# Second row's MLP and down product ahead of the first attention scores, gate and V tiles in other PSUM banks, mixed scores in another order

## The chip, the cores and the metric

The kernel runs on the 8 cores of one Trainium2 chip. Every core runs the same program on its own 2 of the 16 batch rows, and no core talks to another. The metric is the device time of the slowest core in microseconds (us): 49.84 us is the median of 3 runs of the kernel before (49.68 to 49.84). One core has a matrix engine (TensorE, PE in the rows; its weight loads are PEld), VectorE (DVE), ScalarE (ACT), GpSimd (POOL), SyncE (SP), which only starts transfers here, and 16 DMA engines.

## The reference

Per batch row (128 tokens of 128 features), with a condition vector `cond` for each row, four blocks follow each other:

```
# block 0: gated MLP with an 8-bit activation and a ternary down weight
h  = x * (cond @ norm_w.T + 1) * rsqrt(mean(x*x) + 1e-6)
val, gate = split(h @ up_w.T)                 # 512 each
h  = val * gelu(gate)
y  = act_quant(h) @ weight_quant(down_w).T    # round(h*127/max|h|), ternary weight
x1 = y + x
# block 1: transformer block, 16 heads of 8, modulated by cond
t  = silu(cond @ W_t1.T + b_t1) @ W_t2.T + b_t2
g1, b1, g2, b2, a1, a2 = split(silu(t + fside) @ W_c.T + b_c)
h  = layernorm(x1) * g1 + b1
q, k, v = split(h @ W_qkv.T + b_qkv)
x2 = x1 + a1 * (softmax(q k.T / sqrt(8)) v @ W_o.T + b_o)
x3 = x2 + a2 * (gelu_tanh((layernorm(x2)*g2 + b2) @ W_f1.T + b_f1) @ W_f2.T + b_f2)
# block 2: conditional norm
o  = (layernorm(x3) * weight + bias + tanh(cond @ lin_w.T + lin_b)) * weight + bias
# block 3: adapter whose weights are made from cond
Wd_b, Wu_b = Wd + 0.1*(cond @ Wdd.T + bdd), Wu + 0.1*(cond @ Wdu.T + bdu)
out = o + relu(o @ Wd_b.T + bd) @ Wu_b.T + bu
```

## The kernel before

Each engine has its own program, written out by hand, and runs it in that order; semaphores are the only ties between them (`wait_ge` waits for a count). There is no planner: the order of the code is the order on the engine. The two batch rows of a core are called row 0 and row 1 here (`b` in the code); most steps exist once for each, and the code interleaves them. PSUM is eight banks: four per row, BA, BB, BC, BD, in tensors `banks0` and `banks1`. A bank serves many purposes one after another, so the order of the work is also set by when a bank is read out.

The steps that matter here, with the name in the code and the line of its instruction before the change:

- `up` (L375): one of the two 128x512 products of block 0, gate (`j` = 1) or value (`j` = 0), into banks BB and BA. `gelu` (ACT, L652) reads the gate, `hidden` (DVE, L791) multiplies value and gate, `largest` (L797), `step` and `inverse_step` make the quantization factor, ACT (L673, row 0) or DVE (L936, row 1) writes the rounded `hq`, `turned_hidden` turns it on PE (L397) and ACT copies it out (L657), `ternary_down` (PE, L404) is the down product and `first_residual` (DVE, L858) makes x1.
- `stats` (L843), `moments` (L848), `root` on POOL (L277) and `normed` (L852) are the layer norm on DVE; `turned_norm` (PE, L430) turns it, ACT (L688) applies g1 and b1 and writes `h1T`.
- `keys_in` (L435), `queries_in` (L438) and `values_in` (L443, L444) are the three projections; `keys` on DVE (L866) writes the masked keys `kTm`, ACT writes `qT` (L694) and `v_pad` (L700).
- `plain_scores` (PE, L457): scores with the query in the partitions, one 32-row strip `j` of the matrix engine for each bank, used only for the maxima (`maxima`, DVE, L873). `first_part` and `second_part` (L881, L885) split the maxima in two bf16 parts, `turned_maxima` (PE, L463, all 128 rows of the engine) turns them, `maxima_turned` (DVE, L890) copies them to `maxT`. `turned_scores` (PE, L471) are the scores with the key in the partitions, in the same banks, `less_maxima` (L479) subtracts the maxima by a product, and `exps` (ACT, L710) takes two banks at a time. `values` (L492) are the sums and the products with V.
- `gates` (L411, ACT copy L731) makes the rows a1 and a2; `adapter` (L423) makes the adapter's weights in four steps of eight instructions each; `spread` (L540) spreads three bias rows over the partitions; L547 and L557 are products of the condition path.

PE's fp32 products appear as two instructions each in the rows (two passes), in the instruction order below as one.

## Time and profile before

| | before |
|---|---|
| median of 3 runs | 49.84 us |
| profiled execution, whole | 49.85 us |
| its slowest core (core 5), first to last instruction | 47.8 us |
| the eight cores | 46.8 to 47.8 us |
| PE busy | 41.6 us (87%) |
| DVE, ACT, POOL busy | 26.3, 22.2, 18.6 us |
| TensorE clock granted | 1.000 of full speed on core 5 |
| DMA | 7.14 MB |

The profile is one execution, taken on the slowest core. The span counts from the first to the last instruction of the program; 2.0 us of the time lie outside of it. "Busy" of PE counts pipelined matmuls with modelled ends, so it is no measure of useful work. What matters is the chain of waits that ends last.

### The profile page before, as it was taken

The numbers are of one execution on the slowest core, as the hardware profiler recorded it, in microseconds if no ns is written. First come the engines' busy times: TensorE is split into PE (matmuls) and PEld (weight loads), VectorE is DVE, ScalarE is ACT, GpSimd is POOL, SyncE is SP. The second block draws the span as 40 slices with busy tenths as digits, with TensorE's granted clock in tenths as the row PEclk, the third lists the DMA queues.
The fourth block names the chain that finished last, engine by engine and source line by source line (L and its number), as shares of the span: only waits on it lengthen the run. The fifth ranks groups of instructions, "written<-read, shape, count | busy, mean of one in ns | idle before, by whom it ended". The sixth has DMA issues, their size and how long they took to land.

```text
span 47.8 us, 1194 instructions; the slowest of 8 cores (46.8 to 47.8 us)
## 1 busy us (share of the span) xinstructions
PE 41.6 (87%) x453; PEld 27.1 (57%) x453; DVE 26.3 (55%) x81; ACT 22.2 (46%) x50; POOL 18.6 (39%) x44
## 2 busy tenths in 40 slices
PE   3999998699798899959998999999999999987800
PEld 1327422556455764514897789587485985563700
DVE  2931500799389899999829930949941142430310
ACT  0096005835997580306509705993258093333300
POOL 3304891030060390054799578884040040046000
PEclk9999999999999999999999999999999999999997
DMA  0495699999999999999671000000000000030011
GB/s 0 101 296 80 240 281 348 297 303 316 295 343 306 307 322 355 357 350 316 247 230 33 6 14 0 0 0 14 0 0 0 7 0 0 6 104 0 0 55 55
DMA packets 2791, 7.14 MB, mean 150 GB/s; under 512 B 449, under 2 KB 1505, under 8 KB 2274
## 3 DMA queue, kind: packets, MB, share of 16 engines
q1 hardware_dynamic: 2496, 6.93, 47.1%
q10 hardware_dynamic: 290, 0.14, 1.2%
q8 instruction: 3, 0.05, 0.4%
q14 instruction: 2, 0.02, 0.1%
HBM read 6.68 MB, written 0.13 MB: 143 GB/s over the span
## 4 chain that ended last, share of the span: by engine, by line
PE 43%; DMA 14%; DVE 10%; ACT 10%; issue 8%; POOL 6%; SPq 3%; POOLq 0%; DVEq 0%
DMA wdown<-downT_dram 14%; PE banks L423 6%; PE banks L492 5%; PE banks L520 5%; PE banks L471 5%; ACT probs L710 4%; PE banks L509 4%; PE banks L430 3%; POOL rstd L277 2%; DVE xn L852 2%; DVE rden L895 2%; PE banks L375 2%; PE banks L504 2%; POOL a_row L285 2%; PE banks L479 2%
## 5 line engine op out<-in xcount | busy, mean ns | idle before, releaser
L277 POOL TENSOR_TENSOR rstd<-mv,neghalf 128x1 f32<-128x1 f32 x6 | 3.3, 553 | 10.8 <-DVE mv L848 10.8
L873 DVE TENSOR_REDUCE nmax<-banks 128x4 f32<-128x512 f32 x8 | 5.1, 678 | 1.1 <-PE banks L457 1.1
L710 ACT ACTIVATE probs<-banks 128x1024 f32<-128x1024 f32 x4 | 4.0, 1023 | 3.4 <-PE banks L479 3.4
L375 PE MATMUL banks<-wup,hT 128*128 128x512 f32 x8 | 4.4, 630 | 0.2 <-DMA wup<-valT_dram 0.2
L471 PE MATMUL banks<-qT,kTm 32*128 32x128 f32 x64 | 3.9, 285 | 0.0
L358 PE MATMUL banks<-const-bfloat16-1.0 128*128 128x512 bf16 x7 | 3.1, 627 | 0.8 <-PEq L1037 0.8
L471 PEld LDWEIGHTS banks<-qT,kTm 32*128 32x128 f32 x64 | 3.4, 185 | 0.5 <-ACT probs L710 0.3
L457 PE MATMUL banks<-kTm,qT 32*128 32x512 f32 x16 | 3.6, 635 | 0.0
L843 DVE BATCH_NORM_STATS2 st<-banks 128x6 f32<-128x128 f32 x4 | 1.2, 298 | 4.3 <-PE banks L520 3.7
L791 DVE SCALAR_TENSOR_TENSOR hid<-banks,rinv,gate 128x512 f32<-128x512 f32 x2 | 1.5, 750 | 3.2 <-PE banks L375 3.1
L716 ACT ACTIVATE g2T<-banks,cpk 128x128 f32<-128x128 f32 x8 | 2.3, 369 | 2.0 <-PE banks L509 2.0
L306 POOL TENSOR_TENSOR wf_s<-wc,a_row 128x512 f32<-128x512 f32 x2 | 2.5, 1269 | 0.9 <-DVE mparts L885 0.9
L492 PE MATMUL banks<-probs,ones_pad 128*32 128x128 f32 x64 | 2.6, 278 | 0.3 <-ACT probs L710 0.2
L652 ACT ACTIVATE gate<-banks,rinv 128x512 f32<-128x512 f32 x2 | 1.4, 684 | 3.0 <-PE banks L375 3.0
L852 DVE TENSOR_SCALAR xn<-banks,mv,rstd 128x128 f32<-128x128 f32 x4 | 1.6, 407 | 2.0 <-POOL rstd L277 2.0
L895 DVE RECIPROCAL rden<-banks 128x128 f32<-128x128 f32 x2 | 1.9, 957 | 1.3 <-PE banks L492 1.3
L430 PE MATMUL banks<-ident,xn 128*128 128x128 f32 x6 | 1.9, 309 | 0.8 <-DVE xn L852 0.7
L353 PE MATMUL banks<-sel,identb 128*128 128x512 bf16 x6 | 2.5, 506 | 0.0
L266 POOL TENSOR_SCALAR z<-z 128x2 f32<-128x2 f32 x2 | 0.4, 192 | 5.3 <-ACT z L678 2.8
L520 PEld LDWEIGHTS banks<-wf_s,g2T 128*128 128x128 f32 x16 | 1.9, 191 | 0.8 <-issue 0.8
L285 POOL TENSOR_TENSOR a_row<-a_raw,rowb 128x256 f32<-128x256 f32 x2 | 1.5, 750 | 2.3 <-ACT a_raw L731 1.8
L423 PE MATMUL banks<-wdu,hl 128*32 128x256 f32 x32 | 2.3, 388 | 0.0
(143 smaller groups left out, 97.9 us busy)
## 6 DMA issues: line engine op xcount, KB each, us to landing
wdd<-wdd_dram SPq DMA_DIRECT2D x2, 1024.0 KB, 11.4
wdu<-wdu_dram SPq DMA_DIRECT2D x2, 1024.0 KB, 17.3
wb<-wb_dram SPq DMA_DIRECT2D x1, 576.0 KB, 7.2
wc<-wc_dram SPq DMA_DIRECT2D x1, 576.0 KB, 14.2
wup<-gateT_dram SPq DMA_DIRECT2D x1, 256.0 KB, 2.9
wup<-valT_dram SPq DMA_DIRECT2D x1, 256.0 KB, 5.7
wdown<-downT_dram SPq DMA_DIRECT2D x1, 256.0 KB, 6.5
wa<-wa_dram SPq DMA_DIRECT2D x1, 256.0 KB, 19.1
```

Source lines behind the costliest of these rows:

```text
L277: pool.tensor_tensor(rstd[:, n, b:b + 1], mv[:, n, b, 1:2], neghalf[:, 0:1], ALU.pow).then_inc(s[f"rstd{k}_ready"], 1)
L358: pe.matmul(bank(0, BD, NC * P), one[:, 0:P], one, start=True, stop=True)
L375: pe.matmul(bank(b, j, FF), hT[:, b, :], wup[:, j * FF:(j + 1) * FF], start=True, stop=True).then_inc(s["u_done"], 1)
L423: mm = pe.matmul(dst[j * STRIP:(j + 1) * STRIP, :], hl[:, o:o + STRIP], w[:, i, j, :], start=(i == 0), stop=(i == GI - 1))
L430: pe.transpose(bank(b, i), xn[:, n, b, :], ident[:, :]).then_inc(s[done], 1)
L457: pe.matmul(bank(b, j, NC * P), qT[strip(j), b, :], kTm[strip(j), b].rearrange("p c k -> p (c k)"), start=True, stop=True).then_inc(s["s_d ...
L471: pe.matmul(bank(b, j, P, c * P), kTm[strip(j), b, c, :], qT[strip(j), b, :], start=(c == 0), stop=False)
L492: mm = pe.matmul(pb[b][c * STRIP:(c + 1) * STRIP, (BA, BB)[den], 0:P], w, probs[:, b, slot, c * P:(c + 1) * P], start=(slot == 0), stop=(s ...
L520: mm = pe.matmul(bank(b, BC), g2T[:, b, c, :], wf2_s[:, b, c, :], start=False, stop=(c == NF - 1))
L710: act.activation(probs[:, b, js, :], pb[b][:, js, :], ACT.Exp, scale=SM_SCALE).then_inc(s["probs_ready"], 1)
L873: dve.tensor_reduce(nmax[:, b, j], pb[b][:, j, :].rearrange("p (c k) -> p c k", k=P), AX_X, ALU.max, negate=True).then_inc(s["max_ready"], 1)
L895: dve.reciprocal(rden[:, b, :], bank(b, BB)).then_inc(s["rden_ready"], 1)
```

## The change

1. PE: row 1's gate product moves ahead of the sum of the down weight (L388), and its value product right behind it. Before, the value product stood behind row 0's down product.
2. ACT: `gelu(1)` moves ahead of `turned_hidden(0)`; the table load for exp moves ahead of the copy of the bias rows. DVE: `hidden(1)` moves ahead of row 0's first residual, `largest(1)` ahead of row 0's norm, and `keys(0)` behind row 1's quantization.
3. PE: `turned_hidden(1)` moves ahead of `keys_in(0)`, `ternary_down(1)` ahead of `plain_scores(0)`; `gates(0)` stands directly behind row 0's turned norm. The gate tiles lie in `banks0` BB and `banks1` BB instead of BB and BD of `banks1`, and row 1's V in BB instead of BD.
4. PE: the adapter's steps stand as two, one and one instead of three and one. DVE: `keys(1)` moves ahead of `maxima(0, 3)`, and two small conditional vectors go to the end of the stage. The four small writes of `hl` become one, with a mask `strip_of` made at the start.
5. PE: `turned_maxima(0)` moves from ahead of the mixed scores to behind `plain_scores(1)` of strips 2 and 3, and two of the turned scores of strip 3 come ahead of the product that subtracts the maxima.

The core of the diff:

```diff
         def gate_bank(b):
...
-            return bank(1, (BB, BD)[b], 2 * D)
+            return bank(1 - b, BB, 2 * D)
+
+        def values_bank(b):
+
+            return bank(b, (BD, BB)[b])
...
             mm.then_inc(s["vec1_done"], 1)
-            pe.wait_ge(s["hT_ready"], 2)
+            up(1, 1)
             pe.wait_ge(s["dsum_ready"], 1)
...
                       ).then_inc(s["dtot_done"], 1)
-            up(1, 1)
+            up(1, 0)
...
             def gates(b):
...
-                pe.wait_ge(s["cvec_ready"], 1)
+                pe.wait_ge(s["gate_ready"], S - b)
                 pe.matmul(gate_bank(b), z2[:, 3, b:b + 1].broadcast_to([P, P]), wb[:, W_C + 4 * D:W_C + 6 * D],
...
             def values_in(b):
...
-                pe.wait_ge(s[("rowb_ready", "turns_ready")[b]], 1)
-                pe.matmul(bank(b, BD), h1T[:, b, :], wb[:, W_V:W_V + D], start=True, stop=False)
-                pe.matmul(bank(b, BD), ident[:, 0:1].broadcast_to([P, P]), rows[:, R_BV:R_BV + D],
+                pe.wait_ge(s[("rowb_ready", "araw_ready")[b]], (1, S)[b])
+                pe.matmul(values_bank(b), h1T[:, b, :], wb[:, W_V:W_V + D], start=True, stop=False)
+                pe.matmul(values_bank(b), ident[:, 0:1].broadcast_to([P, P]), rows[:, R_BV:R_BV + D],
                           start=False, stop=True).then_inc(s["v_done"], 1)
...
                 for j in js:
-                    if j == BD:
+                    if j == (BD, BB)[b]:
                         pe.wait_ge(s["v_ready"], b + 1)
+                    if j == (BB, BD)[b]:
+                        pe.wait_ge(s[("araw_ready", "turns_ready")[b]], 1)
                     pe.matmul(bank(b, j, NC * P), qT[strip(j), b, :],
...
             pe.matmul(cb[:, 0:S], wt2[:, :], z1[:, 3, :], start=True, stop=True).then_inc(s["vec2_done"], 1)
+            turned_hidden(0)
             spread(0)
-            turned_hidden(0)
+            ternary_down(0)
             spread(1)
-            ternary_down(0)
-            up(1, 0)
...
             mm.then_inc(s["cvec_done"], 1)
+            gates(1)
             turned_norm(0, 0, BC, "xn1_ready", "xn1T_done")
-            gates(1)
+            gates(0)
+            turned_hidden(1)
             keys_in(0)
...
             values_in(0)
-            turned_hidden(1)
+            ternary_down(1)
             plain_scores(0, range(NJ))
-            ternary_down(1)
-            gates(0)
-            pe.wait_ge(s["araw_ready"], 1)
-            pe.wait_ge(s["hl_ready"], 2)
-            adapter(0, range(0, 3))
+            pe.wait_ge(s["cvec_ready"], 1)
+            pe.wait_ge(s["hl_ready"], 1)
+            adapter(0, range(0, 2))
             turned_norm(0, 1, BC, "xn1_ready", "xn1T_done")
-            adapter(0, range(3, GI))
+            adapter(0, range(2, 3))
             keys_in(1)
             queries_in(1)
+            adapter(0, range(3, GI))
             values_in(1)
-            turned_maxima(0)
-            pe.wait_ge(s["araw_ready"], S)
             turned_scores(0, range(0, JH), range(0, 2))
...
             turned_scores(0, range(0, JH), range(3, NC))
+            turned_maxima(0)
+            turned_scores(0, range(NJ - 1, NJ), range(0, 2))
             less_maxima(0, 0)
-            turned_scores(0, range(JH, NJ), range(0, 1))
+            pe.wait_ge(s["maxT_ready"], 1)
+            turned_scores(0, range(JH, NJ - 1), range(0, 1))
             plain_scores(1, range(0, 1))
-            turned_scores(0, range(JH, NJ), range(1, 2))
+            turned_scores(0, range(JH, NJ - 1), range(1, 2))
             plain_scores(1, range(1, 2))
...
                            ).then_inc(s["hq_ready"], 1)
+            gelu(1)
             turned_hidden(0)
-            gelu(1)
             act.wait_ge(s["z2_ready"], 1)
             act.activation(z2[:, 1, :], z2[:, 0, :], ACT.Tanh, scale=0.5).then_inc(s["th2_ready"], 1)
+
+            act.activation(warm[:, :], neghalf[:, 0:1], ACT.Exp)
             act.wait_ge(s["spread_done"], 2)
             act.copy(rowb[:, :], bank(0, BD, 4 * D)).then_inc(s["rowb_ready"], 1)
-
-            act.activation(warm[:, :], neghalf[:, 0:1], ACT.Exp)
...
                 act.copy(v_pad[:, b, 0:NH * STRIP].rearrange("p (h e) -> p h e", e=STRIP)[:, :, VZ:STRIP],
-                         bank(b, BD).rearrange("p (h e) -> p h e", e=DH)).then_inc(s["v_ready"], 1)
+                         values_bank(b).rearrange("p (h e) -> p h e", e=DH)).then_inc(s["v_ready"], 1)
...
             gates(1)
+            turned_hidden(1)
             queries(0)
             placed_values(0)
-            turned_hidden(1)
             gates(0)
             normed(1, G1, BC, "xn1T_done", h1T, "h1T_ready")
+            queries(1)
             adapter_turns(0)
-            queries(1)
             placed_values(1)
...
                               mybir.AxisListType.XY, ALU.add).then_inc(s["mask_ready"], 1)
+            dve.tensor_reduce(strip_of[:, :], ident[:, :].rearrange("p (j r) -> p j r", r=STRIP), AX_X, ALU.add
+                              ).then_inc(s["strip_ready"], 1)
             dve.tensor_reduce(sel_col[:, :], ident[:, :].rearrange("p (j r) -> p j r", r=STRIP)[:, :, 0:NPART * NC]
...
+            hidden(1)
             first_residual(0)
...
             moments(0, 0)
-
-            hidden(1)
+            largest(1)
             normed(0, x1[:, 0, :], 0)
...
                               vec(V_BC, 4).unsqueeze(2).broadcast_to([P, 4, S]), ALU.add).then_inc(s["cvec_ready"], 1)
-            largest(1)
             step(1)
...
                               ).then_inc(s["hq_ready"], 1)
-            keys(0)
             out_step(1)
             dve.wait_ge(s["ld_cpk"], 16)
-            for q in range(GD):
-                r = slice(CD * q, CD * (q + 1))
-                h = dve.tensor_scalar(hl[r, WIN + S * q:WIN + S * (q + 1)], cpk[r, V_COND:V_COND + S], 0.1, None,
-                                      ALU.mult)
-                if q >= GD - 2:
-                    h.then_inc(s["hl_ready"], 1)
-            maxima(0, 0)
+            dve.wait_ge(s["strip_ready"], 1)
+            dve.scalar_tensor_tensor(out=hl[:, WIN:WIN + S * GD].rearrange("p (q b) -> p q b", b=S),
+                                     in0=vec(V_COND, S).unsqueeze(1).broadcast_to([P, GD, S]), scalar=0.1,
+                                     in1=strip_of[:, :].unsqueeze(2).broadcast_to([P, GD, S]),
+                                     op0=ALU.mult, op1=ALU.mult).then_inc(s["hl_ready"], 1)
+            keys(0)
             first_residual(1)
...
             stats(0, x1[:, 1, :], 1)
+            moments(0, 1)
+            maxima(0, 0)
+            normed(0, x1[:, 1, :], 1)
+            maxima(0, 1)
+            maxima(0, 2)
+            keys(1)
+            maxima(0, 3)
+            first_part(0)
+            second_part(0)
+            maxima_turned(0)
+            for j in (2, 3, 0, 1):
+                maxima(1, j)
+            first_part(1)
+            second_part(1)
+            maxima_turned(1)
             dve.tensor_scalar(w2[:, :], vec(V_L2W), vec(V_L2W), None, ALU.mult).then_inc(s["w2_ready"], 1)
...
                               ).then_inc(s["c2_part"], 1)
-            moments(0, 1)
-            maxima(0, 1)
-            normed(0, x1[:, 1, :], 1)
-            maxima(0, 2)
-            maxima(0, 3)
-            first_part(0)
-            second_part(0)
-            keys(1)
-            maxima_turned(0)
-            for j in (2, 3, 0, 1):
-                maxima(1, j)
             dve.wait_ge(s["c2_part"], 1)
...
             dve.tensor_scalar(c2[:, 1, :], c2[:, 0, :], vec(V_L2B), None, ALU.add).then_inc(s["c2_ready"], 1)
-            first_part(1)
-            second_part(1)
-            maxima_turned(1)
```

How PE's order changes at the first place, from the end of row 0's projections (`banks0`) to row 1's projections (`banks1`). Before:

```order
L444 MATMUL banks0<-rows,ident 128x128
L397 MATMUL banks1<-ident16,hq 128x128 x4
L457 MATMUL banks0<-kTm,qT 128x512 x4
L404 MATMUL banks1<-down16,hqT 128x128 x4
L411 MATMUL banks1<-wb,z2 128x256
L423 MATMUL banks1<-wdd,hl 32x256 x12
L430 MATMUL banks1<-ident,xn 128x128
L423 MATMUL banks1<-wdd,hl 32x256 x4
L435 MATMUL banks1<-h1T,wb 128x128
```

And in the changed kernel, where the lines are L402 for `turned_hidden`, L409 for `ternary_down`, L416 for `gates`, L464 for `plain_scores`, L428 for `adapter` and L440 for `keys_in`:

```order
L416 MATMUL banks1<-wb,z2 128x256
L402 MATMUL banks1<-ident16,hq 128x128 x4
L440 MATMUL banks0<-h1T,wb 128x128
L443 MATMUL banks0<-h1T,wb 128x128
L448 MATMUL banks0<-wb,h1T 128x128
L449 MATMUL banks0<-rows,ident 128x128
L409 MATMUL banks1<-down16,hqT 128x128 x4
L464 MATMUL banks0<-kTm,qT 128x512 x4
L428 MATMUL banks1<-wdd,hl 32x256 x8
L435 MATMUL banks1<-ident,xn 128x128
L428 MATMUL banks1<-wdd,hl 32x256 x4
L440 MATMUL banks1<-h1T,wb 128x128
```

Row 1's turned hidden tile, its down product and the second gate product now stand ahead of row 0's scores, and two adapter steps instead of three ahead of row 1's turned norm.

The second place on PE is the mixed stretch of row 0's turned scores and row 1's plain scores. Before:

```order
L463 MATMUL banks0<-identb,mparts 128x128
L471 MATMUL banks0<-qT,kTm 128x128 x4
L457 MATMUL banks1<-kTm,qT 128x512
L471 MATMUL banks0<-qT,kTm 128x128 x2
L457 MATMUL banks1<-kTm,qT 128x512
L471 MATMUL banks0<-qT,kTm 128x128 x2
L479 MATMUL banks0<-maxT,sel 128x128 x8
```

And in the changed kernel (L478 the turned scores, L464 the plain ones, L470 the turned maxima, L486 the subtraction):

```order
L478 MATMUL banks0<-qT,kTm 128x128 x4
L464 MATMUL banks1<-kTm,qT 128x512
L478 MATMUL banks0<-qT,kTm 128x128 x2
L464 MATMUL banks1<-kTm,qT 128x512
L478 MATMUL banks0<-qT,kTm 128x128 x2
L470 MATMUL banks0<-identb,mparts 128x128
L478 MATMUL banks0<-qT,kTm 128x128 x2
L486 MATMUL banks0<-maxT,sel 128x128 x8
```

The turned maxima moved from the head of the stretch into its middle, directly ahead of the subtraction that needs them.

On DVE, the norm of row 1 and the maxima of row 0, in the changed kernel (L868 x1, L883 maxima, L862 norm, L876 keys, L895 second part of the maxima):

```order
L868 SCALAR_TENSOR_TENSOR x1<-banks1,osc,x 128x128
L853 BN_STATS st<-x1 128x6
L858 BN_AGGR mv<-st 128x2
L883 TENSOR_REDUCE nmax<-banks0 128x4
L862 TENSOR_SCALAR xn<-x1,mv,rstd 128x128
L883 TENSOR_REDUCE nmax<-banks0 128x4 x2
L876 SCALAR_TENSOR_TENSOR kTm<-banks1,cpk,mask 128x512
L883 TENSOR_REDUCE nmax<-banks0 128x4
```

Before, the first maxima stood ahead of x1 of row 1, the second ahead of the norm, and the keys of row 1 behind all four maxima of row 0 and their two parts.

## Rows read from the trace of the kernel before

**Rows 1.** Chain of waits of core 5: start us, us, what.

```profile
20.86 0.36 DVE xn L852
...
25.12 1.03 ACT probs L710
...
26.28 1.08 PE banks L492 x32
...
27.51 0.73 PE banks L471 x13
...
36.42 0.57 PE banks L423 x8
...
39.20 1.00 PE banks L423 x16
```

**Rows 2.** Timeline of PE, early: start, us, line, tiles, form, idle before.

```profile
9.18 0.35 PE L388 MATMUL banks<-wmean,ones 128*128 128x1 f32 x2 [0.20 <-ACT down_abs L663]
9.40 1.10 PE L375 MATMUL banks<-wup,hT 128*128 128x512 f32 x2
10.34 0.28 PE L547 MATMUL banks<-z,wt 128*128 128x2 f32 x2
...
12.41 0.38 PE L404 MATMUL banks<-down,hqT 128*128 128x128 f16 x4 [0.29 <-ACT hqT L657]
...
14.88 0.33 PE L430 MATMUL banks<-ident,xn 128*128 128x128 f32 x1 [0.22 <-DVE xn L852]
15.05 0.60 PE L411 MATMUL banks<-wb,z 128*128 128x256 f32 x2
```

**Rows 3.** Timeline of DVE, the steps of row 1 and the keys.

```profile
12.83 0.35 DVE L858 SCALAR_TENSOR_TENSOR x<-banks,osc,x 128x128 f32<-128x128 f32 x1 [0.72 <-PE banks L404]
...
13.81 0.75 DVE L791 SCALAR_TENSOR_TENSOR hid<-banks,rinv,gate 128x512 f32<-128x512 f32 x1
...
15.91 0.49 DVE L936 TENSOR_SCALAR hq<-hid,qs 128x512 f16<-128x512 f32 x1
16.42 0.75 DVE L866 SCALAR_TENSOR_TENSOR kTm<-banks,cpk,mask 128x512 f32<-128x512 f32 x1
...
18.38 0.69 DVE L873 TENSOR_REDUCE nmax<-banks 128x4 f32<-128x512 f32 x1
19.10 0.35 DVE L858 SCALAR_TENSOR_TENSOR x<-banks,osc,x 128x128 f32<-128x128 f32 x1
```

**Rows 4.** Timeline of PE from the first plain scores to row 1's keys.

```profile
17.22 1.29 PE L457 MATMUL banks<-kTm,qT 32*128 32x512 f32 x8
18.44 0.40 PE L404 MATMUL banks<-down,hqT 128*128 128x128 f16 x4
18.68 0.65 PE L411 MATMUL banks<-wb,z 128*128 128x256 f32 x2
...
21.26 0.33 PE L430 MATMUL banks<-ident,xn 128*128 128x128 f32 x1 [0.50 <-DVE xn L852]
...
22.23 0.46 PE L435 MATMUL banks<-h1T,wb 128*128 128x128 f32 x2
```

**Rows 5.** Timeline of PE, the mixed stretch of scores.

```profile
23.35 0.49 PE L471 MATMUL banks<-qT,kTm 32*128 32x128 f32 x4
...
24.37 0.59 PE L457 MATMUL banks<-kTm,qT 32*128 32x512 f32 x1
24.40 0.33 PE L479 MATMUL banks<-maxT,sel 32*128 32x128 bf16 x6
...
25.62 0.45 PE L479 MATMUL banks<-maxT,sel 32*128 32x128 bf16 x5
```

**Rows 6.** Timeline of PE and DVE, row 1's turned maxima inside its turned scores.

```profile
27.51 0.73 PE L471 MATMUL banks<-qT,kTm 32*128 32x128 f32 x16
28.17 0.23 PE L463 MATMUL banks<-identb,mparts 128*128 128x128 bf16 x1
...
28.44 0.23 DVE L890 COPY maxT<-banks 128x128 bf16<-128x128 bf16 x1 [0.77 <-PE banks L463]
```

More of the change, by code:

```diff
@@ L83, in build_program @@
         sel_col = sb("sel_col", [P, NC])
+        strip_of = sb("strip_of", [P, NJ])
         mask = sb("mask", [P, NC])
@@ L171, in build_program @@
             const_ready rows_zero spread_done rowb_ready ones_ready eps_ready ident_ready ident16_ready pads_ready ones_pad_ready hl_zero hl_ready
-            sel_part sel_ready scale0_done vec1_done scale0_ready hT_ready ms_ready mse_ready rinv_ready
+            strip_ready sel_part sel_ready scale0_done vec1_done scale0_ready hT_ready ms_ready mse_ready rinv_ready
             z1_ready th1_ready s1_part s1_ready vec2_done z2_ready th2_ready s2_part s2_ready cvec_done cvec_ready
```

## The prediction, made before the changed kernel was run

> **What bounds the kernel now.** I read four views. The chain of waits comes first: the reader is to see that in the stretch the change touches it runs from the norm of row 1 (DVE at 20.86), through PE, to the first exponentials at 25.12, to the value products at 26.28 and to row 1's turned scores at 27.51 [rows 1]. From there to the end the change moves nothing but two small DVE operations, so what the kernel gains or loses is how far the point "27.51" moves. Then PE's timeline: PE is busy nearly all the time, but not with what is needed next. It stands 0.50 us before row 1's turned norm at 21.26, because the norm came late, and 0.29 and 0.22 us before row 0's down product and turned norm [rows 2, 4]. Then DVE's timeline shows why the norm is late: x1 of row 1 is made at 19.10, right behind the down product at 18.44, and that stands behind the plain scores of row 0 at 17.22, though its input, `hq`, started at 15.91 and took 0.49 [rows 3, 4]. Last the mixed stretch of scores [rows 5] and the one place where the trace shows a full-width transpose between 32-row products [rows 6].
>
> **Part 1, row 1's MLP earlier.** The gate product of row 1 stood at 9.40, behind a product that waited for ScalarE until 9.18 [rows 2]. Without that wait it starts about 8.95 and ends by 10.05; the small product (0.35) then ends near 10.3, and DVE takes its sum up only after the quantization factor of row 0, about then, so nothing is lost. The value product (again about 0.95 of PE from start to start, 9.40 to 10.34 in the rows' spacing) ends at about 11.2, ahead of the wait for `hq` of row 0. The GELU of row 1 falls on ScalarE in the time in which PE turns `hq` of row 0; at most it delays row 0's down product at 12.41 [rows 2] by 0.1. On DVE `hidden(1)` (0.75) then starts at 12.0 instead of 13.81 and fits ahead of x1 of row 0 at 12.83 [rows 3], a wait before; row 0's norm is kept. `largest(1)` fits into the wait for POOL. So `hq` of row 1 starts at about 15.15 to 15.2 instead of 15.91, 0.75 earlier. The extra mask at the start and the one write in place of four to `hl` lie off the path and I cost them at nothing; the four writes stood between the keys and the first maximum.
>
> **Part 2, up to row 0's plain scores.** PE turns norm 0 at 14.88 as before. `gates(0)` (0.60) [rows 2] fits behind it, until 15.6; `turned_hidden(1)` starts at 15.7 as `hq` is ready, and the keys of row 0 follow 0.25 later, at 15.95 instead of about 15.85. The masked keys started at 16.42 only because DVE was busy with `hq` until then [rows 3]; now they can start at 16.4 as the product ends. So they are ready at the same time, and the plain scores start at 17.22 as before [rows 4]. The down product of row 1 fits ahead of them (0.24 from start to start, 18.44 to 18.68), and ScalarE has the hidden tile out by about 16.75. I take 0; the bounds are -0.1 and +0.7, the latter if `hq` gains nothing and the turned hidden tile at 16.45 holds the keys.
>
> **Part 3, row 1's norm and keys.** The down product ends at 17.3, x1 of row 1 starts at about 17.35 instead of 19.10. From x1 to the norm the rows show 1.76 (19.10 to 20.86) with one maximum and two small operations between [rows 1, 3]; with one maximum of 0.69 still between, the norm starts by 19.1 and is out by 19.45. PE's order now bounds: plain scores from 17.22 to 18.44, two adapter steps 1.00 [rows 1], turned norm at 19.45. From there to the keys of row 1 the rows show 0.97 (21.26 to 22.23), in which one adapter step lies; so keys at 20.4 instead of 22.23, 1.8 earlier. From the keys to the first turned scores it was 1.12 (22.23 to 23.35) [rows 4, 5], and one adapter step of 0.57 [rows 1] now stands in it: 20.4 + 1.12 + 0.57 = 22.1. The stretch starts 1.25 earlier. On DVE row 1's keys (0.75) now stand ahead of the last maximum: product out at 20.9, keys to 21.65, maximum to 22.3, the two parts to 22.7. That is about as late as before, but PE asks for it only at 23.6.
>
> **Part 4, the mixed stretch.** Before: 23.35 to 25.09, 1.74. The rows say what ended it. The subtracting products started from 24.40 and took 0.33, so they were over at 24.75, yet the exponentials started at 25.12. Ahead of them in PE's order stands the second pass of row 1's plain scores of strip 3, from 24.37 for 0.59, until 24.96 [rows 1, 5]: products are told done in order. Now the turned maxima stand between these and need all rows of the engine. Rows 6 price that: the transpose starts 0.07 before the modelled end of what ran (27.51 + 0.73 against 28.17), and so does not overlap with the strips; DVE starts the copy 0.27 later and takes 0.23, and some 0.05 pass until PE goes on. So in the new stretch: 24.96 - 23.35 - 0.07 = 1.54 until the transpose, 0.27 + 0.28 until the subtraction starts, 0.40 for its eight products: 2.49, 0.75 more than before. Bounds: if strips ran on beside the transpose, only what stood ahead of it counts and the stretch keeps 1.74; if the subtraction cannot start as the copy ends, 3.0.
> The Trainium skill, "TensorEngine Tiling (Array Packing)", Key Properties, says that changing the tiling mode drains the engine. By that rule the move is against the change, since the transpose stood before at a place where the mode changed anyway; rows 6 agree with it. By the rule the stretch is the 2.49 above, and without it 1.74.
> The first exponentials start at 22.1 + 2.49 + 0.03 = 24.62 instead of 25.12, and end at 25.65. The second half: from the first subtraction (24.40) to the last product's end (25.62 + 0.45 = 26.07) it was 1.67 [rows 5]. It now starts at 22.1 + 2.09 = 24.19 and holds less by two small products: 25.86. That is behind the first exponentials, so the second ones start at 25.9 and end at 26.9. The value products start at 25.9 too, and from their start to row 1's turned scores it was 1.23 (26.28 to 27.51) [rows 1]: 27.13 instead of 27.51, **0.38 earlier**, of which the exponentials would allow 0.47. Row 1's maxima on DVE are over at about 26.8, in time.
>
> **Sum.** 0 + 1.25 - 0.75, less 0.12 at the second half: 0.4. POOL would cap it only at over 1 us, since its scaled weights wait for row 1's maxima, which also come earlier. The profiled execution took 49.85, as the median of 49.84 does: 49.85 - 0.4 = **49.45 us**. About 0.5% (0.25 us) is what can be told from no change.
>
> **Rivals.**
> 1. The transpose does not drain what counts, or overlaps: the stretch keeps 1.74, the exponentials start at 23.9 and the second half at 25.0; DVE's parts of the maxima (22.7, then the copy, 23.25) allow it. Gain about 1.1: 48.75 us. For it: in rows 5 strips do overlap; against: rows 6.
> 2. The gain in front is eaten. `hq` of row 1 comes 0.35 late (a GELU that waits, DVE that is held at x1 of row 0), the keys of row 0 behind it as well, and PE's stretch starts at 22.45: no change, 49.8. For it: PE's queue is now behind a wait for `hq` that stood later before; against: each of the moved pieces has a wait to lie in.
> 3. Slower: row strips do not overlap in the second half. Row 1's plain scores of strips 0 and 1 stand behind the subtraction with few products between. If strip 1 runs only as strip 0 is through, the second half is longer by one score product (two passes, about 0.8) and ends at 26.7; the exponentials end at 27.75 and row 1's turned scores start at 27.9: +0.4, 50.25 us. It decides from 0.5 us more in that half. Against it: the eight passes of the plain scores at 17.22 took 1.29 in all while one takes 0.59 [rows 4, 5], so strips overlap.
>
> **Chances.** Forecast 0.55 (own range 49.15 to 49.65), rival 1 0.12, rival 2 0.22, rival 3 0.11. Faster by over 0.5%: 0.71 (most of the forecast, rival 1 and a little of rival 2); within: 0.19; slower: 0.10. The range for 8 in 10 takes in rival 1's price nearly and no change: 48.8 to 49.9.
>
> **What would show it.** `hq` of row 1 at 15.2 and the plain scores at 17.2 show parts 1 and 2; the keys of row 1 at 20.4 and turned scores at 22.1 show part 3. In part 4 the transpose should start 1.5 us into the stretch and the exponentials at 24.6, with ScalarE idle for some 0.2 us between the first two. PE's wait at 21.26 should be gone and a new one stand ahead of the subtraction, for the copy of the maxima. Wrong: plain scores after 17.6, a transpose less than 1.2 us into the stretch, or a chain that runs over POOL's weights.

## The result, and the profile of the changed kernel

The changed kernel took 49.48 us (median of 7 runs, 49.25 to 49.78) against 49.93 us for the kernel before (7 runs, 49.68 to 50.26): a ratio of 0.989, 95% interval 0.985 to 0.993. That is 0.45 us less. Forecast were 49.45 us and 0.4 us less. In some executions of any kernel here some cores are granted a lower clock or the time is over 1.5% above the kernel's fastest; every ratio below is formed without these. The profiled execution took 49.45 us; its slowest core is core 1 with a span of 47.4 us (47.3 in the head of its page), where core 5 before had 47.8. The page of the profile after, its head and its first part:

```profile
span 47.3 us, 1192 instructions; the slowest of 8 cores (46.7 to 47.4 us)
PE 41.5 (88%) x453; PEld 26.9 (57%) x453; DVE 26.5 (56%) x79; ACT 22.1 (47%) x50; POOL 18.6 (39%) x44
```

Busy times are those of before; only the order is another. The chain of waits of core 1 after (start us, us, what), against [rows 1]:

```profile
11.14 0.67 ACT gate L660
...
20.50 0.46 PE banks L440 x2
...
27.07 0.73 PE banks L478 x16
...
38.75 1.00 PE banks L428 x16
```

The norm of row 1 (DVE, 20.86 in [rows 1]) is gone from the chain. Two step sizes are to be seen: row 1's turned scores start 0.44 earlier (27.07 for 27.51), and the last adapter step 0.45 earlier (38.75 for 39.20). Nothing was given back behind the stretch.

Core 1 here started its first products about 0.05 later than core 5 did before. Where kernels are compared below, times are therefore moved by one constant for each core, so that the quantization factor of row 0 (DVE, at about 10.3) stands at the same time in all; aligned so, 27.56 became 27.07. The slowest core flatters this a little: in the kernel before, aligned, the same step starts at 27.43 to 27.46 on cores 0 to 4 and at 27.56 on cores 5 to 7, while after the change it starts at 27.07 on all eight. So the gain there is 0.36 to 0.49 us, according to the core; why three cores were later is not shown.

PE's timeline after (start, us, line, tiles, form, idle before), from row 1's turned hidden tile to the value products:

```profile
15.72 0.40 PE L402 MATMUL banks<-ident,hq 128*128 128x128 f16 x4
...
17.32 1.28 PE L464 MATMUL banks<-kTm,qT 32*128 32x512 f32 x8
...
19.53 0.33 PE L435 MATMUL banks<-ident,xn 128*128 128x128 f32 x1
...
20.50 0.46 PE L440 MATMUL banks<-h1T,wb 128*128 128x128 f32 x2
20.79 0.39 PE L443 MATMUL banks<-h1T,wb 128*128 128x128 f32 x2
21.11 0.64 PE L428 MATMUL banks<-wdd,hl 128*32 128x256 f32 x8
21.68 0.49 PE L448 MATMUL banks<-wb,h1T 128*128 128x128 f32 x2
22.00 0.39 PE L449 MATMUL banks<-rows,ident 128*128 128x128 f32 x2
22.32 0.38 PE L478 MATMUL banks<-qT,kTm 32*128 32x128 f32 x2
22.35 0.69 PE L464 MATMUL banks<-kTm,qT 32*128 32x512 f32 x1
...
23.19 0.59 PE L464 MATMUL banks<-kTm,qT 32*128 32x512 f32 x1
...
23.71 0.23 PE L470 MATMUL banks<-identb,mparts 128*128 128x128 bf16 x1
23.87 0.59 PE L478 MATMUL banks<-qT,kTm 32*128 32x128 f32 x3
24.26 0.23 PE L486 MATMUL banks<-maxT,sel 32*128 32x128 bf16 x2
...
25.29 0.44 PE L486 MATMUL banks<-maxT,sel 32*128 32x128 bf16 x7
25.86 0.64 PE L499 MATMUL banks<-probs,ones_pad 128*32 128x128 f32 x16
```

The wait of 0.50 ahead of the turned norm [rows 4] is gone. The new cost lies in the mixed stretch: the transpose (L470) stands 0.52 behind the start of the last strip product, and the subtraction (L486) 0.55 behind the transpose. DVE's timeline after, for the same steps:

```profile
12.07 0.74 DVE L801 SCALAR_TENSOR_TENSOR hid<-banks,rinv,gate 128x512 f32<-128x512 f32 x1
...
15.18 0.49 DVE L945 TENSOR_SCALAR hq<-hid,qs 128x512 f16<-128x512 f32 x1
...
17.33 0.35 DVE L868 SCALAR_TENSOR_TENSOR x<-banks,osc,x 128x128 f32<-128x128 f32 x1
...
21.50 0.75 DVE L876 SCALAR_TENSOR_TENSOR kTm<-banks,cpk,mask 128x512 f32<-128x512 f32 x1 [0.88 <-PE banks L440]
...
23.09 0.17 DVE L895 TENSOR_TENSOR mparts<-nmax,mparts 128x16 bf16<-128x16 f32 x1
23.98 0.22 DVE L900 COPY maxT<-banks 128x128 bf16<-128x128 bf16 x1 [0.71 <-PE banks L470]
```

`hidden(1)`, `hq` and x1 of row 1 stand where the forecast put them (12.0, 15.15 to 15.2, 17.35). ScalarE's timeline after, the exponentials of row 0:

```profile
24.70 1.02 ACT L718 ACTIVATE probs<-banks 128x1024 f32<-128x1024 f32 x1 [1.95 <-PE banks L486]
25.92 1.02 ACT L718 ACTIVATE probs<-banks 128x1024 f32<-128x1024 f32 x1 [0.20 <-PE banks L486]
```

### The profile page after: what moved, and what is told of

Its sections match the earlier page's. It is cut to its first block, busy times and chain, and to the rows that moved or that the text cites. A ratio compares the mean times of both kernels' runs of the same rounds, so it can differ in the third digit from the quotient of the medians.

```text
span 47.3 us, 1192 instructions; the slowest of 8 cores (46.7 to 47.4 us)
## 1 busy us (share of the span) xinstructions
PE 41.5 (88%) x453; PEld 26.9 (57%) x453; DVE 26.5 (56%) x79; ACT 22.1 (47%) x50; POOL 18.6 (39%) x44
## 3 DMA queue, kind: packets, MB, share of 16 engines
q1 hardware_dynamic: 2496, 6.93, 49.4%
## 4 chain that ended last, share of the span: by engine, by line
PE 51%; DVE 14%; DMA 12%; ACT 8%; issue 5%; POOL 2%; SPq 2%; DVEq 0%
DMA wup<-valT_dram 12%; PE banks L428 9%; PE banks L478 7%; PE banks L527 5%; ACT probs L718 4%; PE banks L464 4%; PE banks L516 4%; PE banks L499 3%; POOL rstd L282 2%; PE banks L380 2%; DVE rden L905 2%; PE banks L435 2%; PE banks L511 2%; DVE xn L862 2%; DVE hid L801 2%
## 5 line engine op out<-in xcount | busy, mean ns | idle before, releaser
L883 DVE TENSOR_REDUCE nmax<-banks 128x4 f32<-128x512 f32 x8 | 5.2, 683 | 0.5 <-PE banks L464 0.5
L478 PE MATMUL banks<-qT,kTm 32*128 32x128 f32 x64 | 4.2, 290 | 0.1
L464 PE MATMUL banks<-kTm,qT 32*128 32x512 f32 x16 | 3.9, 636 | 0.0
L478 PEld LDWEIGHTS banks<-qT,kTm 32*128 32x128 f32 x64 | 3.5, 185 | 0.6 <-ACT probs L718 0.4
L862 DVE TENSOR_SCALAR xn<-banks,mv,rstd 128x128 f32<-128x128 f32 x4 | 1.6, 408 | 2.0 <-POOL rstd L282 2.0
L876 DVE SCALAR_TENSOR_TENSOR kTm<-banks,cpk,mask 128x512 f32<-128x512 f32 x2 | 1.5, 750 | 1.5 <-PE banks L440 1.5
L428 PE MATMUL banks<-wdd,hl 128*32 128x256 f32 x32 | 2.3, 388 | 0.0
L428 PE MATMUL banks<-wdu,hl 128*32 128x256 f32 x32 | 2.3, 388 | 0.0
L696 ACT ACTIVATE h1T<-banks,cvec 128x128 f32<-128x128 f32 x2 | 0.9, 458 | 3.0 <-PE banks L435 3.0
```

The lines of the kernel that those rows point to most:

```text
L428: mm = pe.matmul(dst[j * STRIP:(j + 1) * STRIP, :], hl[:, o:o + STRIP], w[:, i, j, :], start=(i == 0), stop=(i == GI - 1))
L464: pe.matmul(bank(b, j, NC * P), qT[strip(j), b, :], kTm[strip(j), b].rearrange("p c k -> p (c k)"), start=True, stop=True).then_inc(s["s_d ...
L478: pe.matmul(bank(b, j, P, c * P), kTm[strip(j), b, c, :], qT[strip(j), b, :], start=(c == 0), stop=False)
L862: dve.tensor_scalar(xn[:, n, b, :], src, mv[:, n, b, 0:1], rstd[:, n, b:b + 1], ALU.subtract, ALU.mult).then_inc(s[f"xn{n + 1}_ready"], 1)
L883: dve.tensor_reduce(nmax[:, b, j], pb[b][:, j, :].rearrange("p (c k) -> p c k", k=P), AX_X, ALU.max, negate=True).then_inc(s["max_ready"], 1)
```

## The experiments

The theory after the result: the change is made of two parts of opposite sign. The front (parts 1 to 3 of the prediction) is worth about 1.1 to 1.2 us, and the new mixed order (its part 4) costs about 0.7 of it, mainly because a full-width transpose waits until the 32-row products ahead of it are through (here called the drain). The rivals: the mixed order is right now that the front is early (the old one would wait for the maxima), or the front gains little. The base of each diff is named; a diff shows its core.

**The mixed order of before in the changed kernel.** Base: the kernel after.

```diff
+turned_maxima(0)
 turned_scores(0, range(0, JH), range(0, 2))
 ...
-turned_maxima(0)
-turned_scores(0, range(NJ - 1, NJ), range(0, 2))
 less_maxima(0, 0)
-pe.wait_ge(s["maxT_ready"], 1)
```

> The changed kernel, but the mixed scores in the order of the kernel before (turned maxima at their head). Theory A (the front gains 1.2 us at the start of the stretch, the new order gives 0.65 back, but the old order can't be used as long as the keys of row 1 stand ahead of the last maximum on VectorE): the parts of the maxima are ready at 23.3, PE waits for them until then instead of starting at 22.3, the first exponentials start at 25.1 to 25.3 and the kernel takes about 49.9 us. Rival B (the new order itself costs, whatever VectorE does): exponentials at 24.1, about 48.9 us. Rival C (the order of the stretch makes no difference, since products of different strips overlap anyway): 49.5 us, exponentials at 24.7.

Ratio 0.992 (0.987 to 0.997), within the noise the same as that of the whole change (0.989). The time behind the ratio, 49.4 to 49.8 us, is less than the 49.9 expected. Its PE timeline, in the times of its core 0 (1.14 earlier than aligned, clock 1.000), has the price:

```profile
22.17 0.23 PE L470 MATMUL banks<-identb,mparts 128*128 128x128 bf16 x1 [0.91 <-DVE mparts L893]
```

The drain is gone, but PE now waits 0.91 us for the parts of the maxima, since the changed kernel has DVE make row 1's keys ahead of the last maximum. Aligned, the first exponentials start at 25.09, as expected, and 0.39 later than in the changed kernel; row 1's turned scores start at 27.29, 0.22 later. So the old order needs DVE's old order too.

**The mixed order and DVE's order of before.** Base: the kernel above, on DVE:

```diff
-keys(1)
 maxima(0, 3)
 first_part(0)
 second_part(0)
+keys(1)
 maxima_turned(0)
```

> The changed kernel with the mixed scores in the order of before and, on VectorE, the keys of row 1 behind the four maxima and their two parts again. Theory A: the parts are ready by 21.8, PE turns them at 22.3 without a wait, the stretch takes 1.75 us again, the first exponentials start at 24.2 to 24.3, row 1's turned scores at 26.5 to 26.7, and the kernel takes 49.0 us, 0.4 to 0.5 less than the changed kernel. Rival C: 49.5 us. Rival D (the keys of row 1, now ready at 22.55, hold row 1's plain scores and with them the maxima of row 1): 49.5 to 49.9 us, with PE waiting for VectorE at row 1's turned scores.

48.88 against 50.07 us, ratio 0.976 (0.973 to 0.980): 1.2 us less than before, and about 0.7 less than the changed kernel. PE's timeline, in the times of its core 3 (0.22 later than aligned):

```profile
22.45 0.22 PE L470 MATMUL banks<-identb,mparts 128*128 128x128 bf16 x1
22.60 0.38 PE L478 MATMUL banks<-qT,kTm 32*128 32x128 f32 x2
...
23.47 0.59 PE L464 MATMUL banks<-kTm,qT 32*128 32x512 f32 x1
...
23.59 0.22 PE L486 MATMUL banks<-maxT,sel 32*128 32x128 bf16 x2
```

There is no idle time ahead of the transpose, and the subtraction starts 0.12 behind the last strip product, where the changed kernel needs 1.07 (23.19 to 24.26). ScalarE's timeline of the same core shows the two exponentials back to back, in one row of two:

```profile
24.22 2.03 ACT L716 ACTIVATE probs<-banks 128x1024 f32<-128x1024 f32 x2 [1.25 <-PE banks L486]
```

**The new mixed order alone.** Base: the kernel before.

```diff
-turned_maxima(0)
 pe.wait_ge(s["araw_ready"], S)
 ...
+turned_maxima(0)
+turned_scores(0, range(NJ - 1, NJ), range(0, 2))
 less_maxima(0, 0)
+pe.wait_ge(s["maxT_ready"], 1)
```

> The kernel before, with the new order of the mixed scores alone. Theory A: the stretch starts at 23.3 as before and takes 2.35 to 2.5 us instead of 1.75, the first exponentials start at 25.7 to 25.8 instead of 25.1 and the kernel is 0.5 to 0.65 us slower than before: 50.4 us. Rival C: no change, 49.9 us. Rival E (the new order gains by itself, as more products lie beside the copy of the maxima): 49.6 us or less.

50.91 against 50.07 us, ratio 1.017 (1.014 to 1.020): slower by 0.84 us, more than the 0.5 to 0.65 expected. ScalarE's timeline, in the times of its core 0 (0.61 earlier than aligned):

```profile
25.30 1.02 ACT L712 ACTIVATE probs<-banks 128x1024 f32<-128x1024 f32 x1 [2.15 <-PE banks L479]
```

Aligned, the first exponentials start at 25.91 against 25.17 before, +0.74, where part 4 had worked out 0.75. Row 1's turned scores lose some more: they start at 28.32 to 28.37, against 27.43 to 27.56 before. With that the four corners are there:

| | order of before in the mixed stretch | new order |
|---|---|---|
| front of before | 1 | 1.017 |
| new front | 0.976 | 0.989 |

**DVE's order of before under the new mixed order.** Base: the kernel after, with the same DVE edit as above and nothing else.

> The changed kernel with only VectorE's order of before (keys of row 1 behind the four maxima of row 0 and their parts), the mixed scores in the new order. Theory A (the transpose of the new order waits for the strips and not for the maxima): no change against the changed kernel, 49.3 to 49.5 us, the transpose still 1.4 to 1.5 us into the stretch though its input is ready before the stretch. Rival I (the late parts of the maxima set the transpose): it starts earlier and the kernel gains 0.3 us or more.

49.58 against 50.07 us, ratio 0.990 (0.984 to 0.995). Aligned, the transpose, the subtraction and both exponentials stand at 23.71, 24.26, 24.70 and 25.92, as in the changed kernel. The parts of the maxima are earlier and nobody takes them up: the transpose stands behind the strips. With this kernel in the last corner (0.990 in place of 0.989) DVE's order is that of before in all four, and the table's lower row shows the mixed order alone. DVE's new order costs nothing beside the new mixed order and a wait of 0.91 us beside the old one, so the 0.7 us come back only when both are put back. Within the new front only `hidden(1)` and one adapter step were tested by themselves (below); how the rest of its gain divides among parts 1 to 3 and the single write of `hl` is open.

**The price of width.** Base: the 48.88 us kernel. One extra transpose of all 128 rows, of which nobody uses the result, in the middle of the strips:

```diff
 turned_scores(0, range(0, JH), range(3, NC))
+pe.wait_ge(s["maxT_ready"], 1)
+pe.transpose(maxima_bank(), identb[:, :], identb[:, :])
 less_maxima(0, 0)
```

> The kernel of e2 (front of the changed kernel, old order of the mixed scores, keys of row 1 behind the parts) plus one more full-width bf16 transpose of the identity, whose result nobody reads, at the place where the changed kernel has its turned maxima (behind row 1's plain scores of strip 3 and the last turned scores of strips 0 and 1, ahead of the subtraction). Theory A (a full-width product waits until all strips are through): it starts about 1.4 to 1.55 us into the stretch, the subtraction starts at 24.0 to 24.1 instead of 23.37, the first exponentials 0.35 to 0.5 us and row 1's turned scores 0.4 to 0.7 us later than in e2: 49.4 us. Rival G (it runs beside the strips, and the new order's price is the trip of the maxima through VectorE alone): under 0.1 us, 48.9 us.

And at the same place with the same wait one 32-row product, of which nobody uses the result either:

```diff
+pe.matmul(bank(0, BC), identb[strip(2), :], sel[strip(2), 0, :], start=True, stop=True)
```

> As e5, but the extra product has the form of its neighbours: 32 rows (strip 2), bf16, 128x128. Theory A: it costs its own 0.05 us or nothing, 48.9 us, and so the price in e5 is the width. Rival H (any product more at this place costs as much, since strip 2 is the one that ends last): same time as e5, 49.2 us or more.

49.44 us (ratio 0.988, 0.980 to 0.997) with the wide one and 48.87 (0.975, 0.970 to 0.981) with the narrow one, on the same chip; the two intervals overlap at the edge, and the traces tell the kernels apart. PE's timeline with the wide one:

```profile
22.50 0.38 PE L478 MATMUL banks<-qT,kTm 32*128 32x128 f32 x2
...
23.37 0.59 PE L464 MATMUL banks<-kTm,qT 32*128 32x512 f32 x1
...
23.89 0.23 PE L591 MATMUL banks<-identb 128*128 128x128 bf16 x1
24.05 0.23 PE L486 MATMUL banks<-maxT,sel 32*128 32x128 bf16 x2
```

With the narrow one:

```profile
22.48 0.38 PE L478 MATMUL banks<-qT,kTm 32*128 32x128 f32 x2
...
23.35 0.59 PE L464 MATMUL banks<-kTm,qT 32*128 32x512 f32 x1
...
23.47 0.21 PE L591 MATMUL banks<-sel,identb 32*128 32x128 bf16 x1
23.47 0.22 PE L486 MATMUL banks<-maxT,sel 32*128 32x128 bf16 x2
```

From the stretch's start the subtraction comes 1.55 later with the wide one (22.50 to 24.05) and 0.99 with the narrow one (22.48 to 23.47), as without either (22.60 to 23.59). Neither one more 32-row instruction nor the wait costs anything; the wide one costs 0.56 us. (It is a transpose and the narrow one is a product; a wide product was not run.) It starts 1.39 into the stretch, exactly as L470 does after the change (22.32 to 23.71). The rule of the Trainium skill that part 4 named ("TensorEngine Tiling (Array Packing)", Key Properties: a change of the tiling mode drains the engine) agrees with these two numbers.

The drain is the larger share of the new order's price, and not all of it. From the stretch's start the subtraction comes 0.99 us later with both orders of before, 1.55 with the extra transpose, and 1.94 in the changed kernel (22.32 to 24.26): 0.56 for the drain and 0.39 for the trip of the maxima through DVE, which the extra transpose does not make. Aligned, row 1's turned scores start at 26.19, 26.70 to 26.89 (by core) and 27.07 in these three kernels.

**Row 1's hidden tile late.** Base: the kernel after; on DVE `hidden(1)` goes back behind row 0's norm.

```diff
-hidden(1)
 first_residual(0)
 ...
 moments(0, 0)
-largest(1)
+hidden(1)
 normed(0, x1[:, 0, :], 0)
 ...
+largest(1)
 step(1)
```

> The changed kernel, but on VectorE the product of value and gate of row 1 and its maximum stand where they stood before (behind the statistics of row 0, and behind the condition vector). Theory A (part 2 of the prediction: the rounded tile of row 1 must be ready at 15.7, PE now waits for it ahead of row 0's keys): the rounded tile starts at 15.9, PE turns it at 16.45 instead of 15.7, all later steps come 0.6 to 0.75 later, 50.1 us. Rival F (there is slack between that tile and row 0's plain scores, as VectorE bounds the keys): 49.5 to 49.7 us.

Only one of its five times can be used, 49.9 us (50.1 was expected, the changed kernel took 49.48), and no ratio is formed from it; the trace is read instead. DVE's and PE's timelines of core 4, whose clock is 1.000 (0.96 earlier than aligned):

```profile
14.94 0.48 DVE L945 TENSOR_SCALAR hq<-hid,qs 128x512 f16<-128x512 f32 x1
...
26.84 0.73 PE L478 MATMUL banks<-qT,kTm 32*128 32x128 f32 x16
```

Aligned, `hq` is at 15.90 (15.18 after), row 0's plain scores at 18.05 (17.32) and row 1's turned scores at 27.80 (27.07). All of the 0.72 to 0.73 us goes through to row 1's turned scores, and to the last adapter step (39.40 to 39.42 for 38.68 on seven of the eight cores, 39.58 on one). That is part 2's upper bound of +0.7 and the mechanism of rival 2 at twice its size. It is real, and what keeps it away is that `hidden(1)` was moved on DVE too.

**The next limit.** Base: the 48.88 us kernel; the adapter step between the queries and the values goes ahead of the keys.

```diff
-adapter(0, range(2, 3))
+adapter(0, range(2, GI))
 keys_in(1)
 queries_in(1)
-adapter(0, range(3, GI))
 values_in(1)
```

> The kernel of e2 with the adapter's steps as two ahead of and two behind row 1's turned norm, none between queries and values of row 1. In the changed kernel each change between adapter steps and full-width products showed 0.32 us from start to start where 0.23 stands within one form. Theory A (forms that change cost about 0.1 each, and PE's order bounds the start of the stretch): keys of row 1 at 20.75 to 20.85 instead of 20.49, start of the stretch at 21.8 to 21.95 instead of 22.37; then the keys on VectorE (ready at 22.3) hold row 1's plain scores, so that of these 0.5 us 0.1 to 0.3 arrive: 48.6 to 48.8 us. Rival (VectorE's keys bound it wholly): 48.9 us or more.

48.38 against 50.07 us, ratio 0.967 (0.960 to 0.973). Aligned, the turned scores of row 0 start 0.44 earlier than in its base (21.93 for 22.37), the first exponentials 0.27 earlier (23.73 for 24.00), but row 1's turned scores only 0.04 (26.15 for 26.19). PE's timeline (core 6, 0.10 earlier than aligned) has the reason:

```profile
21.83 0.60 PE L478 MATMUL banks<-qT,kTm 32*128 32x128 f32 x6
22.26 0.69 PE L464 MATMUL banks<-kTm,qT 32*128 32x512 f32 x1
...
26.05 0.73 PE L478 MATMUL banks<-qT,kTm 32*128 32x128 f32 x16 [0.17 <-DVE nmax L880]
```

Row 1's plain scores start 0.43 into the stretch, where they started 0.03 into it after the change: DVE's masked keys (aligned 21.56) are no earlier than in the base, so the gain in front is lost in that wait, row 1's four maxima come late, and PE waits for them at 26.05. Behind that point the base's cores part: aligned, row 1's exponentials start at 28.14 to 28.16 on five of its eight cores and at 27.98 or 27.99 on three, here at 27.94 or 27.95 on all eight. Why is not shown. The traces so explain 0.04 to 0.2 us, while the times differed by 0.5 (48.38 against 48.88, on two chips). So both kernels were run once more, on one chip:

> The kernel of e7 once more, beside e12 on one chip. Counted from the quantization factor of row 0, the traces have e7's last products only 0.04 us ahead of those of e6 and 0.2 ahead of those of e2, yet its time was 0.5 us under both. Theory J (that 0.5 came from the first 10 us, the landing of the first weights, which varies from run to run and which this edit doesn't touch): 0 to 0.2 us less than e12. Theory K (the edit gains 0.4 us or more, in a way the traces of single cores hide): at least 0.4 us less than e12.

> The kernel of e2 once more, as the partner of e11: 48.9 us where the kernel before takes 50.0.

48.65 us (ratio 0.973, 0.969 to 0.978) and 48.78 us (0.976, 0.972 to 0.980), against 50.03. The two differ by 0.13 us with overlapping intervals; most of the 0.5 did not come again. Both beat the kernel before by 1.2 to 1.4 us and the changed one by 0.7 to 0.8. The 0.13 is of the size that the traces allow, and is not proved either.

**A delay on DVE that nobody forecast.** After the change `kTm` of row 1 starts at 21.50, though the key products (20.50, 0.46) are over at 20.96; DVE is idle for 0.88. For row 0 the same instruction starts 0.55 behind the start of its products (15.96 to 16.51), here 1.00. Two kernels, each run once, test whether this belongs to the moment or to the place in the program. Base of both: the kernel after.

```diff
 maxima(0, 2)
+dve.tensor_scalar(w2[:, :], vec(V_L2W), vec(V_L2W), None, ALU.mult).then_inc(s["w2_ready"], 1)
 keys(1)
 ...
-dve.tensor_scalar(w2[:, :], vec(V_L2W), vec(V_L2W), None, ALU.mult).then_inc(s["w2_ready"], 1)
```

> In the changed kernel VectorE starts the keys of row 1 0.53 us after the key product is done (21.50 after 20.97, 0.48 after its wait has ended), where the keys of row 0 start 0.10 after theirs. Here the small vector w2 is computed directly ahead of the keys of row 1 instead of at the end of the stage, so that they stand one instruction later in VectorE's program, at the same time in the run. Theory X (the delay belongs to a place in VectorE's program, which it reaches while it waits): the keys start 0.1 us after the product, at 21.05 to 21.1. Theory Y (it belongs to the moment: something else that runs then): still 0.5. Total time unchanged within 0.2 us under both, as the delay isn't on the path.

The second moves the first operation on `c2` there as well, with its wait.

> As e9 with both small conditional vectors (w2 and the first half of c2, and its semaphore wait) ahead of the keys of row 1. Theory X: the delay is gone as in e9, or shows at a later instruction; the slow 0.64 us of the second small vector beside GpSimd's scaled weights becomes 0.28 or less, since GpSimd is idle at 20.7. Theory Y: still 0.5 us.

In both the masked keys start at 21.07 aligned, 0.43 earlier, and all milestones behind (transpose, subtraction, exponentials) stay within 0.02. DVE's timeline of the first:

```profile
20.79 0.20 DVE L963 TENSOR_SCALAR w<-cpk 128x1 f32<-128x1 f32 x1
21.31 0.75 DVE L876 SCALAR_TENSOR_TENSOR kTm<-banks,cpk,mask 128x512 f32<-128x512 f32 x1 [0.33 <-PE banks L440]
```

So the delay does not belong to the moment; it goes with what stands ahead of the instruction. Both edits also put an operation into DVE's idle time, which falls from 0.88 to 0.33 us here. A long idle time by itself is not the cause, as row 0's keys come without a delay behind 0.66 us of it; more than that no run tells apart, and the cause stays open. It is harmless here because the transpose waits for the strips anyway.

## Why the prediction was right, point by point

- **Parts 1 and 2** held within 0.1 us: GELU of row 1 at 11.14, `hidden(1)` at 12.07, `hq` at 15.18 (forecast 15.15 to 15.2), turned hidden tile at 15.72 (15.7), plain scores at 17.32 (17.22; 0.05 of the difference is the core's start). Their cover is thin: moved back, `hidden(1)` costs 0.72.
- **Part 3** put the stretch's start at 22.1; it is at 22.32. With 0.05 for the core's start, 0.17 is missing; some 0.05 of it was there already at the keys (20.50 for 20.4). The spacing of PE's rows says what the step left out. From start to start of a product that stands next to a change of width it is 0.32 (20.79 to 21.11 ahead of the adapter, 21.68 to 22.00 behind it, 22.00 to 22.32 ahead of the strips), where before 0.22 or 0.23 stood between the same products with no change next to them. The same product L449 shows both: 0.32 ahead of the strips here, and 0.23 ahead of a full-width transpose in the 48.88 us kernel. Three times 0.1 was missed. And the 1.12 taken from before still held the transpose's own 0.15, which the change moves away. Net some 0.13 too early (1.82 from keys to stretch, for 1.69).
- **DVE's part of it** missed: the keys were put at 20.9 and the maxima's parts at 22.7; they came at 21.50 and were over at 23.26. The step failed mostly on the delay above (0.43 of the 0.56). It cost nothing because of the drain; with the old mixed order it is about half of the wait of 0.91 (an estimate: the parts 0.43 earlier would leave 0.48).
- **Part 4** put the transpose 1.54 into the stretch; it starts at 1.39. The term was taken from [rows 5], and a wait was in it. PE's timeline before has row 1's first plain scores 0.25 into the stretch of 23.35:

```profile
23.60 0.69 PE L457 MATMUL banks<-kTm,qT 32*128 32x512 f32 x1
```

and DVE's timeline before has the masked keys they need, over at 23.55:

```profile
22.80 0.75 DVE L866 SCALAR_TENSOR_TENSOR kTm<-banks,cpk,mask 128x512 f32<-128x512 f32 x1
```

  After the change they start 0.03 into it (22.32 to 22.35), since the keys are there at 22.25. With the front of before and the new order the aligned distance is 1.60 (23.33 to 24.93): the term fitted that kernel and not this one. The next term, 0.55 from transpose to subtraction, was exact (23.71 to 24.26), and so was ScalarE's idle time between the exponentials (0.20 for 0.2). That the transpose waits for the strips came true. So did the reading behind 24.96, that the first exponentials wait for the last plain score product begun ahead of them: in the kernel before they start 0.16 behind its modelled end (24.96, 25.12), and 0.16 again in the 48.88 us kernel (23.47 and 0.59 make 24.06, then 24.22). The forecast wait ahead of the subtraction is not to be seen as idle time, since three strip products stand there (L478 at 23.87). And the second half was put too long: 1.67 from the first subtraction to the end of the last product, measured 1.47 (24.26 to 25.73).
- **Sum.** The errors of part 3 (+0.17) and of part 4 (-0.15) cancel, so 24.62 came as 24.70 less the core's 0.05. Row 1's turned scores: forecast 27.13, measured 27.07 less the same 0.05, so 0.11 early, from the second half. The last term, 1.23 from the value products to those scores, was read on core 5; on cores 0 to 4 of the kernel before it is 1.10, and after the change 1.21 on all. The main mechanism, a gain in front less a drain behind, was right; part of the agreement in the sum is luck.
- **Rivals.** Rival 1 (no drain) falls by the pair of kernels with the extra wide and narrow instruction. Rival 2 exists but did not occur. Rival 3 (row strips that do not overlap in the second half) falls by the trace: the last of its products ends at 25.73 (25.29 and 0.44), not 26.7. POOL's weights entered no chain.
- **What the text did not see.** It forecast the sum of a gain of 1.25 and a loss of 0.75 and did not ask whether the loss has to be taken. The old mixed order with the new front is worth 0.7 us more, once DVE's order of before goes with it.

## What to carry to other kernels

An edit that moves several things can hold a good one and a bad one; run each with and without the other before keeping it. A full-width transpose between row strips makes what follows wait until the strips are through (0.56 us here), so leave it at a place where the width changes anyway and make its input early enough for that place: here one operation moved on DVE (`keys(1)` behind the maxima) pays for it. And a spacing taken from the old trace holds for the new order only if no wait was in it: look for what each row of the old stretch waited for before its length is used as a term.

## What the runs showed of the hardware that was not expected

Three things. First, beside a change between full-width products and those of 32 rows or 32 columns a full-width fp32 product takes about 0.1 us more from start to start (0.32 for 0.22 or 0.23), with no strips to drain.

Second, the 0.43 us that the same DVE instruction loses or not, according to what stands ahead of it. The delay is there on all eight cores of the changed kernel, and on no core of the two kernels with an operation more ahead of the keys.

Third, some small DVE operations last until an operation of POOL's ends. POOL's timeline after, core 1:

```profile
26.00 1.28 POOL L311 TENSOR_TENSOR wf_s<-wc,a_row 128x512 f32<-128x512 f32 x1
27.60 1.27 POOL L311 TENSOR_TENSOR wf_s<-wc,a_row 128x512 f32<-128x512 f32 x1 [0.32 <-DVE mparts L895]
```

DVE's timeline of the same core and stretch:

```profile
26.95 0.35 DVE L891 CAST mparts<-nmax 128x16 bf16<-128x16 f32 x1
...
28.14 0.20 DVE L973 TENSOR_SCALAR w<-cpk 128x1 f32<-128x1 f32 x1
28.26 0.64 DVE L975 TENSOR_SCALAR c<-tanb,cpk 128x2 f32<-128x2 f32 x1
```

The cast ends at 27.30 and POOL's first operation at 27.28; the operation on `c` ends at 28.90 and POOL's second at 28.87. Alone the two take 0.17 and 0.28: the latter in DVE's timeline of the kernel with two operations ahead of the keys, where POOL was idle:

```profile
21.09 0.28 DVE L965 TENSOR_SCALAR c<-tanb,cpk 128x2 f32<-128x2 f32 x1
```

The operation on `w`, one element wide, ran beside POOL's in 0.20. The Trainium skill, "SBUF — State Buffer", Who interferes with whom, says that casts and scalar operations that run in a two-port mode and a GpSimd operation lock each other out for the whole instruction; the two ends, 0.02 and 0.03 us behind POOL's, agree. The operation on `c` repeats it: on all eight cores of the changed kernel, and of six more of the kernels here, it ends 0.01 to 0.03 us behind POOL's, and lasts up to 0.64 us accordingly. In which mode they ran no run shows. Here it cost nothing, since no engine waited for either.
